# Row statistics of x by ScalarE in two summing passes, and 480 table columns by matrix products in place of 472

**Trace summary.** The page is one execution under the profiler, slowest core; times in us unless marked ns, Lnnn a source line. Parts: engine busy times, 40 slices in busy tenths (PEclk is TensorE's granted clock), DMA queues, the critical chain, the costliest instruction groups (busy, mean ns, idle before and its releaser), DMA issues.

```text
span 4017.7 us, 98493 instructions
## 1 busy us (share of the span) xinstructions
PE 3054.0 (76%) x11710; PEld 1851.4 (46%) x11711; DVE 2538.9 (63%) x6458; ACT 653.0 (16%) x1347; POOL 2784.6 (69%) x2937
## 2 busy tenths in 40 slices
PE   6799977777777776777777777777777777757993
PEld 3655534444444343444444444443444444446993
DVE  9599955555555555555555555556565656657666
ACT  0699920000000000000000000000000000023551
POOL 0777767777777776777777776777777777616662
PEclk9899988888787888888888888788888888877996
DMA  3200033333333333333333333333333333331226
GB/s 98 65 1 0 1 87 112 112 112 112 112 112 111 111 111 100 113 112 112 112 112 112 111 111 101 108 112 112 112 112 112 111 108 110 94 121 58 91 91 223
DMA packets 205865, 404.52 MB, mean 101 GB/s; under 512 B 59152, under 2 KB 123408, under 8 KB 205648
## 3 DMA queue, kind: packets, MB, share of 16 engines
q0 software_dynamic: 132576, 335.10, 29.1%
q1 hardware_dynamic: 66688, 60.89, 4.6%
q10 hardware_dynamic: 6384, 6.42, 0.5%
HBM read 355.91 MB, written 46.30 MB: 100 GB/s over the span
## 4 chain that ended last, share of the span: by engine, by line
DMA 35%; PE 15%; issue 15%; POOL 14%; DVE 8%; ACTq 7%; DVEq 3%; SPq 1%; POOLq 0%; ACT 0%
DMA gath<-g_rows,tables 34%; POOL records L635 8%; POOL gath L649 6%; ACTq L842 6%; PE bank L1126 5%; PE bank L1245 5%; DVE acc L1617 2%; PE bank L1256 2%; DVEq L1607 2%; DVE selfp L1352 1%; DMA hT_all<-expert_rows 1%; DVE acc L1745 1%; PE bank L1099 1%; PE bank L1233 1%; SPq L507 1%
## 5 line engine op out<-in xcount | busy, mean ns | idle before, releaser
L649 POOL DMA_INDIRECT gath<-g_rows,tables x2346 | 2226.6, 949 | 748.3 <-ACTq L845 543.8
L1126 PE MATMUL bank<-gath,onehot 128*128 x4998 | 1925.9, 495 | 745.0 <-SPq L510 391.7
L1126 PEld LDWEIGHTS bank<-gath,onehot 128*128 128x128 f32 x4998 | 946.5, 226 | 1618.6 <-issue 1588.0
L1617 DVE TENSOR_TENSOR acc<-acc,bank 128x257 f32 x2499 | 1051.8, 421 | 665.9 <-PE bank L1126 468.4
L1529 DVE TENSOR_TENSOR onehot<-bank,tables 128x1152 f32<-128x1152 f32 (+1 forms) x294 | 379.4, 1291 | 497.7 <-PE bank L1126 357.2
L832 ACT COPY misc<-hT_all 128x256 f32 x147 | 59.4, 404 | 2899.2 <-PE bank L1126 2367.6
L635 POOL DMA_INDIRECT records<-selfp x312 | 313.5, 1005 | 195.5 <-DVE selfp L1394 97.9
L1039 PE MATMUL bank<-selfp 128*128 128x512 f16 x1888 | 317.4, 330 | 1.7 <-DVE selfp L1440 1.7
L1039 PEld LDWEIGHTS bank<-selfp 128*128 128x128 f16 x1888 | 178.9, 98 | 139.9 <-ACT selfp L801 15.4
L801 ACT ACTIVATE selfp<-selfp,tables 128x128 f16<-128x128 f16 x472 | 225.7, 478 | 3.4 <-PE bank L1039 3.4
L1440 DVE TENSOR_SCALAR selfp<-gath,selfp 128x782 f16<-128x782 f16 x472 | 204.5, 433 | 0.0
(11 more groups left out here) (299 smaller groups left out, 1855.8 us busy)
## 6 DMA issues: line engine op xcount, KB each, us to landing
gath<-g_rows,tables POOLq DMA_INDIRECT x2346
g_rows<-wg SPq DMA_DIRECT2D x98, 128.0 KB
hT_all<-expert_rows SPq DMA_DIRECT2D x14, 896.0 KB, 11.5
acc<-in_x SPq DMA_DIRECT2D x7, 896.0 KB, 11.1
g_rows<-gath SPq DMA_DIRECT2D x7, 896.0 KB
wg<-in_x SPq DMA_DIRECT2D x49, 128.0 KB
features<-gath SPq DMA_DIRECT2D x7, 896.0 KB, 4.1
out_rows<-selfp ACTq DMA_DIRECT2D x7, 896.0 KB, 9.1
```

Source lines behind the costliest of these rows:

```text
L649: pool.indirect_dma_start(gath3[:, j % RING, 0:C], None, g_dram[l % 2], bass.IndirectOffsetOnAxis(ap=slot_src[:, j:j + 1], axis=0))\
L1126: pe.matmul(banks[bank_of(b)][:, 0:AW], onehot3[:, b], gath[:, bass.ds(place, AW)], start=True, stop=True).then_inc(summed, 1)
L1617: nc.vector.tensor_tensor(acc[:, row], acc[:, row], banks[bank_of(b)][:, 0:AW], ALU.add)\
```

**Timings so far.**

| what | value |
|---|---|
| time, median of 3 runs | 4019.99 us (4018.42 to 4023.36) |
| the profiled execution's own time, and its span | 4019.44 us, 4017.7 us |
| busy: TensorE, VectorE, ScalarE, GpSimd | 76%, 63%, 16%, 69% |
| up to the first gather of a layer | about 525 us of the span |
| the chain that ended last: gathers' DMA, indirect stores of the table (L635) | 34%, 8% |
| a pair of ScalarE instructions for a column (L789, L801), mean | 385 ns, 478 ns |
| `bn_stats` and `bn_aggr` (L1366, L1372), 49 each, busy | 16.1 us, 3.3 us |

**Task.**

```python
def layernorm(x):                               # over the 256 channels of a node
    m = mean(x); v = var(x)
    return (x - m) / sqrt(v + 1e-5)

h = layernorm(x) @ W_in + b_in                  # x is 6250 x 256
deg = maximum(segment_sum(ones, dst), 1)
for l in range(3):
    agg = segment_sum(h[src], dst) / deg        # gather by src, sum by dst
    h = relu(agg @ W_agg[l] + h @ W_self[l] + b_hid[l])
x = x + h @ W_out + b_out
x = x + experts(layernorm(x))                   # router, top 2 of 6, three matmuls each
```

**Change tried.** ScalarE computes the row statistics of x: a first pass over each of the 49 tiles sums the rows, a second one squares the difference from the mean and sums that (`accum_out`). The passes stand in ScalarE's list ahead of its share in fusing the weights. VectorE's `bn_stats` and `bn_aggr` over x are gone; the statistics of the second normalisation stay as they were. `PE_COLS` is 480 in place of 472, so 304 columns are stored and not 312.

```diff
+SPENT = 5
-PE_COLS = 472
+PE_COLS = 480
 SC_COLS = COLS - PE_COLS
...
         stats = misc[:, BODY * C - NT * 6:BODY * C]
+        row_sums, less_mean, square_sums = (stats[:, r * NT:(r + 1) * NT] for r in range(3))
+        spent_rows = [misc[:, r * C:(r + 1) * C] for r in range(SPENT)]
...
 # ScalarE
                 act.copy(col_counts[0:SEL, h * HCOLS:(h + 1) * HCOLS], banks[h][0:SEL, 0:HCOLS])\
                     .then_inc(counts_copied, 1)
+            act.wait_ge(consts, N_CONSTS)
+            act.wait_ge(x_loaded, 16 * BODIES)
+            def over_rows(first, func, bias, sums):
+                for t in range(NT):
+                    if t >= SPENT:
+                        act.wait_ge(rows_summed, first + t - SPENT + 1)
+                    act.activation(spent_rows[t % SPENT], acc3[:, t, 0:C], func, bias=bias(t),
+                                   accum_out=sums[:, t:t + 1]).then_inc(rows_summed, 1)
+                act.wait_ge(rows_summed, first + NT)
+
+            over_rows(0, ACT.Identity, lambda t: zeros[:, 0:1], row_sums)
+            act.activation(less_mean, row_sums, ACT.Copy, scale=-1.0 / C).then_inc(rows_summed, 1)
+            act.wait_ge(rows_summed, NT + 1)
+            over_rows(NT + 1, ACT.Square, lambda t: less_mean[:, t:t + 1], square_sums)
+            act.activation(rstd[:, :], square_sums, ACT.Sqrt, bias=eps_t[:, 0:1], scale=1.0 / C)\
+                .then_inc(std_ready, 1)
             act.wait_ge(weights_in, 16 * (2 + 2 * LAYERS + 2))
             act.copy(b_wide, bias_in[:, :].unsqueeze(2).to_broadcast([P, KC, P])).then_inc(b_widened, 1)
...
-            act.wait_ge(consts, N_CONSTS)
-            act.wait_ge(var_ready, 1)
-            act.activation(rstd[:, :], mv3[:, :, 1], ACT.Sqrt, bias=eps_t[:, 0:1])\
-                .then_inc(std_ready, 1)
...
 # VectorE, behind the slots of the stored columns
-            dve.wait_ge(consts, N_CONSTS)
-            dve.wait_ge(x_loaded, 16 * BODIES)
-            row_stats(lambda t: acc3[:, t, 0:C])
-            row_scales(1).then_inc(stats_ready, 1)
+            dve.wait_ge(std_ready, 1)
+            link(nc.vector.reciprocal(rstd[:, :], rstd[:, :]))
+            nc.vector.tensor_tensor(nmr[:, :], less_mean, rstd[:, :], ALU.mult).then_inc(stats_ready, 1)
```

More of the change, by code:

```diff
@@ L172, in gnn_moe @@
         stats = misc[:, BODY * C - NT * 6:BODY * C]
+        row_sums, less_mean, square_sums = (stats[:, r * NT:(r + 1) * NT] for r in range(3))
+        spent_rows = [misc[:, r * C:(r + 1) * C] for r in range(SPENT)]
+        assert SPENT * C <= BODY * C - NT * 6
         xT_ring = misc[:, :]
@@ L313, in gnn_moe @@
         std_ready = sem("std_ready")
+        rows_summed = sem("rows_summed")
         stats_ready = sem("stats_ready")
@@ L851, in _ @@
             gather_layer(LAYERS - 1)
-            act.wait_ge(var_ready, 2)
+            act.wait_ge(var_ready, 1)
             act.activation(rstd[:, :], mv3[:, :, 1], ACT.Sqrt, bias=eps_t[:, 0:1])\
@@ L1362, in _ @@
             link(nc.vector.tensor_copy(pos_lo, temp_j))
[L1364 to L1379, removed]
             link(nc.vector.tensor_scalar(minus_b, part_b[:, 0:PE_COLS], -1.0, None, ALU.mult))
@@ L1653, in _ @@
             dve.wait_ge(router_in, 16 * 4)
-            link(row_scales(2))
+            dve.wait_ge(std_ready, 2)
+            link(nc.vector.reciprocal(rstd[:, :], rstd[:, :]))
+            link(nc.vector.scalar_tensor_tensor(nmr[:, :], mv3[:, :, 0], -1.0, rstd[:, :], ALU.mult,
+                                                ALU.mult))
             def feature_rows(i, ring, before):
```

**After the run.** About level: a run takes 0.25% less time than it did.

The changed kernel takes 4009.38 us (median of 12 runs, 4007.44 to 4012.13), against 4020.42 us for the kernel before in the same comparison (12 runs, 4015.07 to 4024.07). The ratio is 0.9975, with a 95% interval of 0.9967 to 0.9982: faster by a quarter of a per cent, 10 to 11 us. The profiled execution took 4009.05 us with a span of 4007.3 us, 10.4 us shorter than the 4017.7 of before.

A forecast was written before the change was run, and what follows sets the result against it. The prediction took the later of two routes into the join, the stores, as the bound: 10.5 us saved, under 1 us lost beside the columns, join 9.5 to 10 us sooner, so 4020 - 10 = 4010 us, range 4005 to 4018.

The forecast's parts named there:

- The stores end last, and eight fewer take 10.5 us off.: GpSimd's indirect stores before the join: they stay the later route, and eight fewer at 1.32 us save 10.5 us.
- The columns become longer by 5.5 us and start 18 us sooner, so they end 12.5 us sooner.: Matrix-product columns before the join: eight more at 0.685 us add 5.5 us, an earlier input layer ends them at 498.
- 98 passes at about 0.51 us take 50 us and fit into ScalarE's idle time.: Row statistics on ScalarE before the fused weights: 50 us of passes fit into 65.42 us idle up to 96.82.
- Stores that move beside the columns cost up to 1 us.: GpSimd's stores while columns run: about 14 more run beside them, each a little longer, costing under 1 us together.
- Nothing behind the join changes.: From the join through the gather layers: the join comes 9.5 to 10 us sooner and the rest stays the same.
- The way to the other side, dear passes.: ScalarE's summing passes: above 0.82 us each they delay fused weights and columns; at 1.2 us, 4050 us; slower given 0.06.

**Why the prediction was right.**

The table of sorted edges is made on two routes: "columns", built by matrix products that ScalarE paces, and "stores", one indirect store of GpSimd for each remaining column. VectorE adds the two tables at the join, and the gather layers start from there. The main cause of the gain is that eight columns fewer are written by indirect stores, at 1.32 us each; moving the row statistics to ScalarE brings no time by itself and makes that shift pay. Each half alone left the time where it was: with the statistics moved and the split kept, 4018.85 us (ratio 0.9998, 0.9988 to 1.0008); with the split moved and the statistics kept, 4021.23 us (1.0002, 0.9993 to 1.0012). Together they took 4009.38 us in place of 4020.42 (0.9975, 0.9967 to 0.9982). Forecast were 4010 us, with 4005 to 4018. The mechanism that the forecast named is the one the runs show: the stores end last, and the room made on the other route lets eight columns move there.

*The stores end last, and eight fewer take 10.5 us off.* Right. There were 311 distances from the first to the last store of before, 410.21 us (104.00 to 514.21), and 303 in 399.46 us after (104.39 to 503.85): 10.75 us less, at 1.319 and 1.318 us a store. The start came 0.39 us later, which the sum had as nothing. Between kernels that build the slots in the same way that start lay anywhere from 103.6 to 104.4 us, so it is not a price of the change. The join moved by 10.43 us and the span by 10.4.

*The columns become longer by 5.5 us and start 18 us sooner, so they end 12.5 us sooner.* Right in both, with one thing left out. The start moved from 187.51 to 169.15 us, 18.4 sooner. Eight columns cost 5.4 us where nothing else differs: with the statistics moved, 472 columns took 322.3 us (168.71 to 490.97) and 480 took 327.6 (169.15 to 496.78); the shift alone made them 5.6 us longer, and eight columns more, 488, another 5.9. What the sum left out is that the same 472 columns run 1.1 us shorter once the statistics are moved, 322.3 us in place of 323.4 (187.51 to 510.92). ScalarE waits about that much less for TensorE: in the lists of the costliest groups the idle time ahead of its second instruction of a column, ended by TensorE, is 3.4 us before (L801) and 2.3 us with the statistics moved (L817), at 472 columns and at 480. In this order the kernel before, the statistics moved alone, and the changed kernel:

```profile
L801 ACT ACTIVATE selfp<-selfp,tables 128x128 f16<-128x128 f16 x472 | 225.7, 478 | 3.4 <-PE bank L1039 3.4
```

```profile
L817 ACT ACTIVATE selfp<-selfp,tables 128x128 f16<-128x128 f16 x472 | 225.5, 478 | 2.3 <-PE bank L1055 2.3
```

```profile
L817 ACT ACTIVATE selfp<-selfp,tables 128x128 f16<-128x128 f16 x480 | 230.5, 480 | 2.3 <-PE bank L1055 2.3
```

So the columns ended 14.1 us sooner, at 496.78, and not 12.5. It cost the forecast nothing, since the columns are the earlier route.

*98 passes at about 0.51 us take 50 us and fit into ScalarE's idle time.* Right: (75.27 - 26.55) / 98 = 0.497 us, 48.7 us in all, and 20 us of idle time are left behind them. The Trainium skill, "ScalarE: Activation LUTs", under "What ACT_TABLE_LOAD costs", gives about (N + 335) / 1.2 ns for an activation of N elements whose bias is a [128,1] pointer operand, by which an estimate for the 256 of a pass is 492 ns; the trace agrees, with means of 493 and 500 ns in the two rounds of passes. That a summing pass came out like a normalising pass is partly luck. A normalising pass is longer (0.587 us), with a scale from memory as well as a bias, and overlaps the next one; a summing pass is shorter, and the separate read of its accumulator, 0.19 us, fills the gap.

*Stores that move beside the columns cost up to 1 us.* The columns start sooner, so 14 more stores run beside them. The cost wasn't there: the mean distance is 1.318 us against 1.319. Stores do not lengthen where the columns begin. In the first 90 us beside the columns the changed kernel's take 0.96 us, 1.26 us apart, as they do alone, but for four single ones; of the 14, one took 1.10 us. Only from 262 us in the kernel before and 264 in the changed one do they take 0.95 to 1.16 us in turn until the columns end. That point hardly moved although the columns started 18 us sooner, and what sets it was not tested. At the other end 7 us of stores, and not 3, were left to run without columns. The timeline of the changed kernel, at three places, with the columns running from 169.15 to 496.78:

```profile
172.72 0.96 POOL L640 DMA_INDIRECT records<-selfp  x1 [0.31 <-issue]
173.98 0.96 POOL L640 DMA_INDIRECT records<-selfp  x1 [0.30 <-issue]
...
267.80 1.03 POOL L640 DMA_INDIRECT records<-selfp  x1 [0.30 <-issue]
269.14 1.14 POOL L640 DMA_INDIRECT records<-selfp  x1 [0.30 <-issue]
...
497.53 0.96 POOL L640 DMA_INDIRECT records<-selfp  x1 [0.31 <-issue]
498.79 0.96 POOL L640 DMA_INDIRECT records<-selfp  x1 [0.30 <-issue]
```

*Nothing behind the join changes.* Right: 3498.1 us from the join to the end in both traces. That they agree to a tenth is luck; single runs of one kernel differ by several us (4007.44 to 4012.13 for the changed one), and within this stretch the 28 matrix products behind the join took 7.66 us before and 8.09 after.

*The way to the other side, dear passes.* It did not come, but its mechanism holds. With 98 further passes, as if each of the 98 cost 0.98 us, the kernel took 4031.94 us (ratio 1.0030, 1.0015 to 1.0045): the fused weights waited, and the columns became the later route, 28.3 us later than with the change. The limit of 0.82 us a pass that the prediction gave was not tried itself.

**What to carry to other kernels.**

Where two routes meet in one join and end almost together, find the lead of the earlier one first. Here it was 2.65 us. Shortening the earlier route brought nothing; moving eight columns to it brought nothing either, since it then became the later one; the shift paid only after that route had been given room. The worth of the next step is read in the same way, from the idle time at the join: 6.4 us of it were left, one further shift of eight columns used them up, and the time moved by no more than it scatters (4008.45 us against 4009.38). An added block of work on an engine with a low busy share is free only up to the moment at which that engine is wanted next, so compare its end with that moment and not with the share.

**What the runs showed of the hardware.**

A running sum costs ScalarE a second instruction per tile, 0.19 us to read the accumulator. It begins 0.1 us before its pass ends, and the next pass begins 0.1 us before the read ends, so passes of 0.49 to 0.50 us start 0.50 us apart. Normalising passes of 0.587 us, without a read, start 0.49 us apart, which is worked out from seven in 3.55 us: (3.55 - 0.587) / 6. They overlap by about 0.09 us, and passes with a running sum in effect do not.

TensorE's granted clock differed in the short chain behind the join, and with it the time of the same work. The stretches of the changed kernel, of the kernel with 488 columns by products, and of the kernel with the shift alone, in the view by windows (stretch, its length, busy time and count of each engine from PE to POOL, granted clock, DMA share, GB/s):

```profile
515.00:518.00 3.00, 1.75 (x7) 1.26 (x7) 1.15 (x3) 0.00 (x0) 2.39 (x3) 0.50 0.16 44
518.00:527.00 9.00, 8.55 (x30) 3.54 (x30) 1.64 (x6) 0.27 (x1) 6.87 (x8) 0.65 0.37 104
```

```profile
513.00:516.00 3.00, 2.08 (x10) 2.00 (x11) 1.52 (x2) 1.16 (x4) 1.61 (x3) 0.50 0.00 0
516.00:518.00 2.00, 1.17 (x6) 0.67 (x4) 0.80 (x2) 0.70 (x3) 1.64 (x2) 0.72 0.45 131
518.00:524.00 6.00, 5.49 (x30) 2.67 (x30) 1.89 (x5) 0.27 (x1) 4.53 (x5) 1.00 0.39 103
```

```profile
527.00:531.00 4.00, 3.25 (x14) 2.67 (x14) 1.32 (x3) 1.46 (x5) 2.70 (x3) 0.50 0.12 36
532.00:540.00 8.00, 7.84 (x30) 3.31 (x30) 1.46 (x5) 0.27 (x1) 6.17 (x7) 0.71 0.40 109
```

In the last stretch of each the same 30 matmuls run. In the changed kernel TensorE idled for 5.26 us, did seven transposes, and then ran them at a mean of 0.65 of 2.4 GHz, so partly at 1.2 GHz: 28 of them took 8.09 us. With 488 columns it did all fourteen transposes in one go, the clock rose before the matmuls began, and the 28 took 5.21 us. The fourteen in one go are not reason enough: with the shift alone TensorE idled as long before them (7.87 us against 7.86), did the same fourteen in the same 3.25 us, and the 28 still took 7.38 us at a clock of 0.71. Why the clock rose sooner in the one trace is not shown. The 2.9 us are not seen in the times either, which scatter by more than that from run to run: the traced run with 488 columns took 4012.24 us, that of the changed kernel 4009.05.
